# A graph network on one core: which queue issues the fill of the empty slots by source

**Profiler page.** One profiled execution on the slowest core, in us unless ns is written; L12 is line 12 of the kernel. 1 busy time (PEld: TensorE's weight loads), 2 busy tenths in 40 slices (PEclk: granted clock), 3 DMA queues, 4 the chain that ended last, 5 costly groups with the idle time before them and its releaser, 6 DMA issues.

```text
span 7202.6 us, 86329 instructions
## 1 busy us (share of the span) xinstructions
PE 4991.1 (69%) x23320; PEld 3448.9 (48%) x23321; DVE 4685.6 (65%) x6412; ACT 2206.9 (31%) x4590; POOL 2869.7 (40%) x2616
## 2 busy tenths in 40 slices
PE   0079429999788885338888466666667999982738
PEld 0046218888666664313333355555556454681213
DVE  1055878866577777979999677777775200038897
ACT  0045324443355441225555112212213100032424
POOL 0000277777777778960000377777771000000000
PEclk9999999999899997669999687887888999976878
DMA  9950014444699998862222466666664133206674
GB/s 283 284 135 1 1 25 131 140 140 139 213 298 311 321 318 275 248 194 68 68 68 66 153 201 206 205 199 201 206 192 85 74 132 132 88 0 193 182 216 144
DMA packets 727062, 1177.56 MB, mean 163 GB/s; under 512 B 274213, under 2 KB 494011, under 8 KB 711538
## 3 DMA queue, kind: packets, MB, share of 16 engines
q1 hardware_dynamic: 264986, 500.46, 22.4%
q10 hardware_dynamic: 344696, 411.87, 18.7%
q0 software_dynamic: 117088, 261.68, 12.0%
HBM read 683.30 MB, written 490.36 MB: 163 GB/s over the span
## 4 chain that ended last, share of the span: by engine, by line
PE 29%; POOL 20%; DVE 18%; DMA 13%; issue 13%; ACTq 6%; SPq 1%; ACT 1%; DVEq 0%; POOLq 0%
POOL slots_by_src L936 12%; PE psall L1452 10%; DVE arena L2133 8%; POOL arena L946 7%; ACTq L959 6%; DMA arena<-table_x,arena 3%; PE psall L1612 3%; DMA arena<-weights_out 3%; PE psall L1545 3%; DVE arena L2331 2%; DMA arena<-weights_in 2%; DVE arena L2126 2%; PE psall L1348 2%; PE psall L1351 2%; DVE arena L2185 1%
## 5 line engine op out<-in xcount | busy, mean ns | idle before, releaser
L946 POOL DMA_INDIRECT arena<-table_x,arena x904 | 1011.9, 1119 | 1249.4 <-DMA arena<-slots_by_src 866.0
L912 POOL DMA_INDIRECT slots_by_block_pair<-arena x806 | 815.4, 1012 | 1087.9 <-DVE arena L1910 821.2
L1522 PE MATMUL psall<-arena 128*65 128x312 f32 (+3 forms) x3000 | 947.7, 440 | 247.5 <-DVE arena L2133 247.3
L936 POOL DMA_INDIRECT slots_by_src<-arena,pos_s x806 | 997.8, 1238 | 249.5 <-issue 239.5
L1545 PE MATMUL psall<-arena 128*125 128x256 f32 x1808 | 574.3, 487 | 498.7 <-DVE arena L2185 498.6
L1107 ACT ACTIVATE arena<-psall 128x250 f32<-128x250 f32 (+2 forms) x1002 | 326.9, 367 | 1624.7 <-PE psall L1557 1156.4
L1479 PE MATMUL psall<-arena 128*128 128x250 f32 x2880 | 663.3, 386 | 150.3 <-ACT psall L1067 67.6
L1452 PE MATMUL psall<-shared_w,arena 128*128 128x256 f32 x3264 | 750.7, 383 | 0.0
L1522 PEld LDWEIGHTS psall<-arena 128*65 128x65 f32 (+1 forms) x3000 | 329.7, 129 | 864.8 <-DVE arena L2133 584.7
L1545 PEld LDWEIGHTS psall<-arena 128*125 128x125 f32 x1808 | 438.8, 249 | 609.3 <-DVE arena L2185 518.8
L2126 DVE SCALAR_TENSOR_TENSOR arena<-arena,as 128x625 f32<-128x625 f32 x750 | 643.0, 858 | 60.3 <-DMA arena<-dst_terms 60.2
(11 more groups left out here) (323 smaller groups left out, 7621.6 us busy)
## 6 DMA issues: line engine op xcount, KB each, us to landing
arena<-slots_by_src SPq DMA_DIRECT2D x113, 1040.0 KB, 4.8
arena<-counts SPq DMA_DIRECT2D x375, 312.5 KB, 3.4
filters<-arena ACTq DMA_DIRECT2D x204, 520.0 KB, 2.7
slots_by_src<-shared_on ACTq DMA_DIRECT2D x8, 9750.0 KB, 78.8
arena<-filters SPq DMA_DIRECT2D x138, 520.0 KB, 5.3
counts<-arena ACTq DMA_DIRECT2D x125, 312.5 KB, 4.2
weights_in<-arena ACTq DMA_DIRECT2D x125, 312.5 KB, 5.8
arena<-counts ACTq DMA_DIRECT2D x25, 1562.5 KB
```

The source lines that it names most:

```text
L912: G.indirect_dma_start(slots_c, bass.IndirectOffsetOnAxis(ap=pos_c[:, j, q:q + 1], axis=0), rec_c[:, c, :], None).then_inc(s["scattered_c" ...
L936: G.indirect_dma_start(slots_s, bass.IndirectOffsetOnAxis(ap=pos_s[:, c:c + 1], axis=0), ring_s[:, g % SLOTS, c % TG, :], None).then_inc(r ...
L946: G.indirect_dma_start(hg[:, f % 2, j, :], None, t_x1, bass.IndirectOffsetOnAxis(ap=pay_s[:, f % 2, j, S_IDX:S_IDX + 1].bitcast(I32), axis ...
L1522: last = MM(ps[gat_bank(n, wn, h_, c)][0:F + 1, 0:z - a], rows, g["e1"][:, q % RE, a:z], start=(b == 0), stop=(b == NT - 1))
```

**Timings so far.**

- median of 3: 7212.22 us (7199.9 to 7216.15)
- profiled execution: 7204.37 us, span 7202.6 us
- granted TensorE clock, mean: 0.887 of full
- busy: PE, DVE, ACT, POOL: 4991.1, 4685.6, 2206.9, 2869.7 us
- DMA: 1177.56 MB, 163 GB/s over the span
- head of the chain of waits: ScalarE's queue (ACTq L959), 6% of the span
- data moved in the first three fortieths of the span: 283, 284, 135 GB/s

**Task.**

```python
def reference(x, src, dst, edge_attr_20, edge_weight, edge_weight_n2, ...):
    x = x + _L0_gnn_ref(_layernorm(x), edges, ...)       # attention, 4 heads of 64
    # L1: filters of edges, x[col] * filt, summed by row
    filt = jax.nn.silu(rbf @ Wf1 + bf1) @ Wf2 + bf2
    msg = x[col] * filt
    agg = jax.ops.segment_sum(msg, row, num_segments=x.shape[0])
    ...
    # L2: two weighted sums over edges and a gate; L3: attention, 1 head, twice, and a small net
```

**Modification.** The loop that issues the fill of `slots_by_src` moves from the head of ScalarE's program to SyncE's, behind the loads of edges, the fill of `slots_by_block_pair` and the loads of the small weights (`W_LOADS`), and ahead of the store of the bucket ends. The transfers themselves and GpSimd's wait for them are as before.

```diff
@@ -670,6 +670,11 @@
             for to, frm in W_LOADS:
                 sp.dma_start(to, frm).then_inc(s["w_small"], 16)
 
+            for n in range(12):
+                a, b = T * n // 12, T * (n + 1) // 12 + n // 11
+                sp.dma_start(vs[:, a:b, :], fill_s.unsqueeze(1).to_broadcast([LANES, b - a, S_REC]))\
+                  .then_inc(s["blank_s"], 16)
+
             sp.wait_ge(s["ends_out"], 1)
             sp.dma_start(d_ends, bends[0:NT, :]).then_inc(s["ends_in"], 16)
             sp.wait_ge(s["r_end"], 1)
@@ -954,10 +959,6 @@
 
 
             act.wait_ge(s["filled"], 1)
-            for n in range(12):
-                a, b = T * n // 12, T * (n + 1) // 12 + n // 11
-                act.dma_start(vs[:, a:b, :], fill_s.unsqueeze(1).to_broadcast([LANES, b - a, S_REC]))\
-                    .then_inc(s["blank_s"], 16)
             act.wait_ge(s["zeroed"], 1)
             act.wait_ge(s["consts"], 3)
```

**Effect.** New time over old: 0.948, so faster.

| | before | after |
|---|---|---|
| median of 8 | 7208.72 us (7197.99 to 7220.11) | 6833.29 us (6822.02 to 6842.16) |
| span of the profiled execution | 7202.6 us | 6828.8 us |
| granted TensorE clock, mean | 0.887 | 0.879 |

The ratio is 0.948, with a 95% interval of 0.9469 to 0.9491: 375 us less. The page of the kernel after, first the busy times, then the rows of PE and ACT in fortieths of the span, and the chain; PE, DVE, ACT and POOL are busy for as long as before, within 4 us.

The account below looks back on a forecast made before the run. The start was taken as bound by ScalarE's instruction stream issuing the fills, the ranking loop by TensorE. 7212 less 370 us from the head gave 6842 us, between 6780 and 6900; faster 0.97.

Parts of the forecast that it names:

- the edges' earlier landing: At the start: edges and small weights, loaded without the fill beside them, may come a few microseconds sooner; not in the sum.
- The head of the chain: At the start: ScalarE's first copy can start at about 35 us, not 405.4; 370 us go.
- The gain carries to the end: Whole kernel: the 370 us from the head come off the total in full, 7212 to 6842 us.
- The ranking loop does not mind the fill: Ranking loop, from 406 us before: bound by TensorE, busy 312.61 of 314 us; a fill beside it should not matter.
- SyncE's slack: SyncE held from about 65 to 468 us; bucket ends stored some 47 us late, nodes' load at 606 us finds queue free.
- GpSimd's scatters beside the end of the fill: GpSimd's first scatters may overlap the end of the fill; 0 to 20 us allowed for them.
- The way to the slower side, a lost clock: TensorE's granted clock 0.82 instead of 0.887 over 4991 us busy: +408 us, 7250 us; slower given 0.02.

**Why the prediction was right.**

**The main cause.** The kernel was 375 us faster because ScalarE no longer stood in its own instruction stream, issuing fills, while the ranking of edges (the first stage, bound by TensorE) waited for its first copy. A fill of 10 MB takes about 35 us to drain at the 284 GB/s that were moved while ScalarE was held. An issue was short (0.4 us) with no fill ahead in the queue, or with one that had been issued 36 us before; directly behind another it lasted about as long as the drain of one (35.4 us). Twelve in a row held ScalarE for 403 us. With the twelve fills back on ScalarE, but 36 us apart inside its ranking loop, each issue was 0.37 us and the kernel took 6833.3 us, the same as after the change: neither the engine nor the queue was the fault, but issuing faster than the queue drains, ahead of work that others wait for.

**The time.** Forecast were 6842 us, as 7212 less 370; measured were 6833.3. The gain was 375.4 us, and the kernel before took 7208.7 us as the median of eight, not the 7212 of the sum. In the traces the span lost 373.8 us: 370.7 of ScalarE's hold, 6.15 of the edges' earlier landing, less 3.0 given back on the way.

**The head of the chain: right.** The prediction took 370 us off, from 405.4 us, where ScalarE came free, to 35 us, since TensorE had its first group ready at 34 us. Measured: ScalarE's table load went from 405.36 to 28.52 us, 376.8 us. Of these, 370.7 are the hold (405.36 less 34.67, which is TensorE's 33.99 plus the 0.68 us that now lie between the two), and 6.15 are the edges, which land sooner when no fill runs beside their load. The prediction said that the edges may come a few microseconds sooner and did not put it in the sum; with one fill left ahead on ScalarE's queue the ranking started 6.3 us later, which is this term by itself.

**The gain carries to the end: right.** GpSimd's first scatter starts 376.8 us earlier (455.1 against 831.9) and its last 377.6 us (1535.5 against 1913.1); the span ends 373.8 us earlier. Some 3 us are given back behind them; where was not followed.

**The ranking loop does not mind the fill: right.** It was forecast to stay bound by TensorE with the fill beside it. From ScalarE's table load to VectorE's sum behind the loop it took 372.8 us beside 269 GB/s and 372.8 us beside 32 GB/s.

**SyncE's slack: right, with the sizes off.** The prediction had SyncE held by the fills from 65 to 468 us, and free before the nodes' load is wanted. It was held from 42.8 to about 438 us, since the small loads ahead of the fills were issued from 16.5 to 42.8 us and no longer from 19.6 to 64.9. Not foreseen: the first transfer behind the fills, small as it is, takes another 37 us to be issued, so SyncE was free at 475 us, and the store of the bucket ends was issued 61 us after it could have been (413.9 us) where 47 us were forecast; it is read back only from 672 us on. The nodes were wanted at 599 us, which leaves 124 us. That this slack is what makes the place good was shown by twelve more fills behind the first: SyncE free at 935 us, the nodes 336 us late, the kernel 299 us slower. It was shown also by the fills ahead of the edges' loads on the same queue: 7255.5 us in one execution, more than the 7208.7 us before the change, although ScalarE issued no fill.

**GpSimd's scatters beside the end of the fill.** The prediction allowed 0 to 20 us for their overlap and left them out of its sum; the 806 scatters took 1080.4 us from the first to the last start against 1081.2 before, so it was nothing. With the twelve more fills, beside them up to 900 us, they took 1099.2 us.

**The way to the slower side, a lost clock: no.** The prediction named a granted clock of 0.82 for TensorE, worth 408 us, as the strongest way to a slower kernel, and gave it little chance. The mean granted clock did fall from 0.887 to 0.879, but TensorE's busy time rose by only 3.9 us, from 4991.1 to 4995.0. Most of the fall is arithmetic: with 374 us of idling at a granted 1.00 taken out of it, the mean of before would be 0.881.

The Trainium skill, "DMA: Bandwidth & Descriptors", section "Issuing engines are not separate DMA queues", says that transfers of all the issuing engines run on the same 16 DMA engines, and that spreading them saves only the issuing sequencer's time, "usually small relative to the DMA itself". The first part agrees with this case: beside the fills the DMA engines moved 284 GB/s when ScalarE issued them and 280 GB/s when SyncE did, and the kernel took 6833.3 us with the fills on either queue once nobody waited for the issuer. The second does not hold for these: back to back, an issue lasted 35.4 us, as long as the fill's own traffic, and that time was nearly the whole gain (370.7 of 373.8 us).

**What to carry to other kernels.**

A large transfer issued right behind another large one cost the issuing engine the drain of a transfer here (35 us), not a fraction of a microsecond. Find the long rows of an engine's issuing part in the timeline, and ask who waits for the next compute instruction of that engine; then either give the transfers to an engine that has nothing due until they drain, behind what is wanted at once, or space them by their drain time inside a loop. On the engine that takes them, count the time to its next load that others need, with one more drain for the first transfer behind them: here 124 us were left.

**What the runs showed of the hardware.**

- The length of an issue depends on what is ahead in its queue: 0.37 to 0.43 us with no fill ahead or with one issued 36 us before, though that one landed only some 3 us later; 24.9 us with one issued 6 us before; 34.5 to 40 us in a row of 10 MB fills from the third on (the second took 49.7 us before the change and 30 us after it); and 36 to 38 us for a load of a third of a megabyte and for a store of 625 numbers when a fill was ahead.
- A stream of fills from SBUF to HBM of about 270 GB/s beside TensorE, ScalarE and VectorE left the length of their loop at 372.8 us, but the first loads of edges landed 6 us later beside one fill.
- A paced fill lands 39.3 us after the start of its issue, one in a row of fills 78.8 us after: the same transfer, with its wait in the queue counted in.
